# Coupled RK4 recurrence: second column half split into a top bank and a low bank, 40 products a stage, and a setup shared with ScalarE

## The diff under test

Half 1 gets two banks by kind, `g_hi1` for its top sums (w_hi by the top of tanh) and `g_low1` for its low sums; half 0 keeps one bank for both. In a stage the 8 top products of half 1 come in the first 16 with w_lo's 8 of half 0; then come 8 products of half 0 of 32 columns, and last 16 low products of half 1. That makes 40 products in place of 32. TensorE adds one to `rough_ready[1]` at the last low product, and the waits on it count both this and VectorE's closing of rough. In the setup one reduction by absolute value stands for two, the scales are published ahead of other small work, and ScalarE writes w_hi and an fp32 copy scaled by 2048 from the transposed block, from which VectorE makes w_lo in one operation.

```diff
--- before.py
+++ after.py
@@ -92,14 +92,13 @@
 
         ident = sb("ident", [P, P])
         c_nat = sb("c_nat", [P, J, N])
-        w_scaled = sb("w_scaled", [P, N])
-        w_rest = sb("w_rest", [P, N])
+        w_up = [sb(f"w_up{i}", [P, N]) for i in range(2)]
         w_hi = sb("w_hi", [P, J, N], fp16)
         w_lo = sb("w_lo", [P, J, N], fp16)
         c_top = sb("c_top", [P, 4])
         inv_s = sb("inv_s", [P, 1])
         s_up = sb("s_up", [P, 1])
-        scales = sb("scales", [P, 2])
+        scales = sb("scales", [P, 3])
         q_top = sb("q_top", [P, 1])
         q_least = sb("q_least", [P, J, B])[:, :, :]
         r_bounds = sb("r_bounds", [P, 2])
@@ -127,14 +126,14 @@
                  "yi", "rz", "rv", "q1_m", "q1_v", "q1_c", "q2_v", "q2_x", "ru", "z", "base3")
         t = {name: sb(name, [P, J, B])[:, :, :] for name in names}
 
-        g_banks = [[ps("g_ps0")], [ps("g_ps1"), ps("g_ps1_odd")]]
+        g_ps0, g_hi1, g_low1 = (ps(name)[:, 0:F] for name in ("g_ps0", "g_hi1", "g_low1"))
+        g_ps0 = g_ps0.rearrange("p (j part b) -> p j part b", j=HJ, part=2)
+        g_top = [g_ps0[:, :, 0, :], g_hi1[:, 0:HF].rearrange("p (j b) -> p j b", j=HJ)]
+        g_low = [g_ps0[:, :, 1, :], g_low1[:, 0:HF].rearrange("p (j b) -> p j b", j=HJ)]
         tf_bank, q_bank = ps("tf_ps", 2), ps("q_ps", 2)
 
         def columns(bank, at):
             return bank[:, :].rearrange("p (j c) -> p j c", j=J)[:, :, at:at + B]
-
-        def g_ps(n, h):
-            return g_banks[h][n % len(g_banks[h])][:, 0:F].rearrange("p (j part b) -> p j part b", j=HJ, part=2)
 
         tf_ps, a_ps, q_ps = columns(tf_bank, 0), columns(tf_bank, B), columns(q_bank, 0)
         xy_ps = ps("xy_ps")
@@ -147,6 +146,7 @@
         top_of_rows, top_of_all, setup_chain = sem("top_of_rows"), sem("top_of_all"), sem("setup_chain")
         weights_turned, weights_taken = sem("weights_turned"), sem("weights_taken")
         setup_turned, scales_ready = sem("setup_turned"), sem("scales_ready")
+        w_hi_ready, weights_read, bias_ready = sem("w_hi_ready"), sem("weights_read"), sem("bias_ready")
         x_in, y_stored = [sem(f"x_in{i}") for i in range(3)], [sem(f"y_stored{i}") for i in range(2)]
         x_turned, hd_ready = sem("x_turned"), sem("hd_ready")
         y_turned, y_ready = sem("y_turned"), sem("y_ready")
@@ -210,9 +210,9 @@
             pe.transpose(setup_ps[:, F:F + J], bias_nat[:, :], ident[0:J, 0:J]).then_inc(setup_turned, 1)
 
             pe.wait_ge(coupling_in, 16)
-            for k in range(J):
+            def turn_weights(k):
                 if k >= 2:
-                    pe.wait_ge(weights_taken, k - 1)
+                    pe.wait_ge(weights_read, k - 1)
                 for j in range(J):
                     last = pe.transpose(wt_ps[k % 2][:, j * P:(j + 1) * P], c_nat[:, j, k * P:(k + 1) * P], ident[:, :])
                 last.then_inc(weights_turned, 1)
@@ -234,36 +234,56 @@
                 pe.transpose(xy_ps[:, j * P:(j + 1) * P], q_all[c % 2][:, j, :, :].rearrange("p t b -> p (t b)"),
                              ident[:, :]).then_inc(y_turned, 1)
 
-            for j in range(J):
-                turn_x(0, j)
+            for k in range(J):
+                turn_weights(k)
+                if k == 1:
+                    for j in range(J):
+                        turn_x(0, j)
             pe.wait_ge(weights_taken, J)
 
-            def small(n, j, k):
-                return pe.matmul(g_ps(n, j // HJ)[:, j % HJ, 1, :], w_lo[:, k, j * P:(j + 1) * P],
-                                 t_hilo[n % 2][:, k, 0, :], start=(j % HJ == 0 and k == 0), stop=False,
-                                 skip_group_check=True)
-
-            def large(n, j, k):
-                return pe.matmul(g_ps(n, j // HJ)[:, j % HJ, :, :], w_hi[:, k, j * P:(j + 1) * P],
-                                 t_hilo[n % 2][:, k, :, :], start=False, stop=(k == J - 1), skip_group_check=True)
+            def block_of(h, kh):
+                return [(j, k) for j in range(h * HJ, (h + 1) * HJ) for k in range(kh * HJ, (kh + 1) * HJ)]
+
+            def product(out, w, rhs, j, k, first):
+                return pe.matmul(out, w[:, k, j * P:(j + 1) * P], rhs, start=first, stop=False, skip_group_check=True)
+
+            def low_of_w(n, h, kh):
+                for j, k in block_of(h, kh):
+                    last = product(g_low[h][:, j % HJ, :], w_lo, t_hilo[n % 2][:, k, 0, :], j, k, h == 0 and j == k == 0)
+                return last
+
+            def low_of_t(n, h, kh):
+                for j, k in block_of(h, kh):
+                    product(g_low[h][:, j % HJ, :], w_hi, t_hilo[n % 2][:, k, 1, :], j, k, j == HJ and k == 0)
+
+            def top(n, h, kh):
+                for j, k in block_of(h, kh):
+                    last = product(g_top[h][:, j % HJ, :], w_hi, t_hilo[n % 2][:, k, 0, :], j, k, j == HJ and k == 0)
+                return last
+
+            def top_and_low(n, h, kh):
+                for j, k in block_of(h, kh):
+                    last = product(g_ps0[:, j, :, :], w_hi, t_hilo[n % 2][:, k, :, :], j, k, False)
+                return last
 
             def couple(n):
-                for kh in range(2):
-                    pe.wait_ge(th_ready[kh], n + 1)
-                    for jh in (1, 0):
-                        if kh == 0 and jh == 0:
-                            pe.wait_ge(q_ready[jh], n + 1)
-                        for j in range(jh * HJ, (jh + 1) * HJ):
-                            for k in range(kh * HJ, (kh + 1) * HJ):
-                                small(n, j, k)
-                for jh in range(2):
-                    for kh in range(2):
-                        if jh == 0:
-                            pe.wait_ge(tl_ready[kh], n + 1)
-                        for j in range(jh * HJ, (jh + 1) * HJ):
-                            for k in range(kh * HJ, (kh + 1) * HJ):
-                                last = large(n, j, k)
-                    last.then_inc(closable[jh], 1)
+                pe.wait_ge(th_ready[0], n + 1)
+                pe.wait_ge(rough_ready[1], 2 * n + 1)
+                top(n, 1, 0)
+                pe.wait_ge(q_ready[0], n + 1)
+                low_of_w(n, 0, 0)
+                pe.wait_ge(th_ready[1], n + 1)
+                top(n, 1, 1).then_inc(closable[1], 1)
+                low_of_w(n, 0, 1)
+                pe.wait_ge(tl_ready[0], n + 1)
+                top_and_low(n, 0, 0)
+                pe.wait_ge(tl_ready[1], n + 1)
+                top_and_low(n, 0, 1).then_inc(closable[0], 1)
+                pe.wait_ge(q_ready[1], n + 1)
+                low_of_t(n, 1, 0)
+                low_of_t(n, 1, 1)
+                low_of_w(n, 1, 0)
+                low_of_w(n, 1, 1).then_inc(rough_ready[1], 1)
 
             for step in range(T):
                 c, s = divmod(step, CH)
@@ -280,13 +300,24 @@
         def _(act):
             act.preload_act_table(ACT.Tanh)
             act.wait_ge(scales_ready, 1)
-            one_over_s, s_h = act.alloc_register("one_over_s"), act.alloc_register("s_h")
+            s_h, s_h_up = act.alloc_register("s_h"), act.alloc_register("s_h_up")
+            one_over_s = act.alloc_register("one_over_s")
+            act.reg_load(s_h, scales[0:1, 1:2].bitcast(u32))
+            act.reg_load(s_h_up, scales[0:1, 2:3].bitcast(u32))
             act.reg_load(one_over_s, scales[0:1, 0:1].bitcast(u32))
-            act.reg_load(s_h, scales[0:1, 1:2].bitcast(u32))
+
+            for k in range(J):
+                act.wait_ge(weights_turned, k + 1)
+                act.activation(w_hi[:, k, :], wt_ps[k % 2], ACT.Copy, scale=s_h).then_inc(w_hi_ready, 1)
+                if k >= 2:
+                    act.wait_ge(weights_taken, k - 1)
+                act.activation(w_up[k % 2][:, :], wt_ps[k % 2], ACT.Copy, scale=s_h_up).then_inc(weights_read, 1)
 
             def take_x(c, j):
                 if j == 0:
                     act.wait_ge(x_turned, J * (c + 1))
+                    if c == 0:
+                        act.wait_ge(bias_ready, 1)
                 act.activation(hd[c % 2][:, :, j, :], xy_ps[:, j * P:(j + 1) * P].rearrange("p (t b) -> p t b", t=CH),
                                ACT.Identity, bias=bias_h[:, j:j + 1], scale=s_h).then_inc(hd_ready, 1)
 
@@ -298,7 +329,7 @@
 
             def tanhs(n, k):
                 for h in range(2):
-                    act.wait_ge(rough_ready[h], n + 1)
+                    act.wait_ge(rough_ready[h], (1 + h) * n + 1)
                     act.activation(t_hi(n, h), half(rough, h), ACT.Tanh, scale=one_over_s).then_inc(th_ready[h], 1)
                 for h in range(2):
                     act.wait_ge(q_ready[h], n + 1)
@@ -423,24 +454,23 @@
                 dve.wait_ge(setup_chain, links[0])
 
             dve.wait_ge(coupling_in, 16)
-            link(dve.tensor_reduce(c_top[:, 0:1], c_nat[:, :, :], AX.XY, ALU.max))
-            link(dve.tensor_reduce(c_top[:, 1:2], c_nat[:, :, :], AX.XY, ALU.min))
```

(33 more changed lines are left out.)

## The computation

```python
def _derivative(q, p, drive, coupling, bias):
    i_couple = jnp.tanh(q) @ coupling.T
    dq = q - q ** 3 / 3.0 - p + drive + i_couple + bias
    dp = EPSILON * (q + ALPHA - BETA * p)
    return (dq, dp)

def _rk4_step(q, p, drive, coupling, bias):   # DT = 0.01
    dq1, dp1 = _derivative(q, p, drive, coupling, bias)
    dq2, dp2 = _derivative(q + 0.5 * DT * dq1, p + 0.5 * DT * dp1, drive, coupling, bias)
    dq3, dp3 = _derivative(q + 0.5 * DT * dq2, p + 0.5 * DT * dp2, drive, coupling, bias)
    dq4, dp4 = _derivative(q + DT * dq3, p + DT * dp3, drive, coupling, bias)
    q_next = jnp.clip(q + DT / 6.0 * (dq1 + 2 * dq2 + 2 * dq3 + dq4), -CLAMP, CLAMP)
    p_next = jnp.clip(p + DT / 6.0 * (dp1 + 2 * dp2 + 2 * dp3 + dp4), -CLAMP, CLAMP)
    return (q_next, p_next)

(_, _), q_trace_tbn = jax.lax.scan(scan_fn, (q0, p0), drive_tbn)   # 256 steps
x = x + jnp.swapaxes(q_trace_tbn, 0, 1)
```

## Baseline

| | |
|---|---|
| median of 3 runs | 1587.28 us (1586.96 to 1588.1) |
| the profiled execution, its own time | 1587.33 us |
| its span in the trace | 1585.2 us |
| granted TensorE clock | 1.0 of full speed |
| busy: VectorE, TensorE, ScalarE, GpSimd | 91%, 78%, 77%, 74% |
| chain that ended last: VectorE, ScalarE, issue | 65%, 26%, 8% |
| first tanh of the first stage begins | 26.00 us |

### One profiled run, no edit

The page is one execution under the profiler, slowest core; times in us unless marked ns, Lnnn a source line. Parts: engine busy times, 40 slices in busy tenths (PEclk is TensorE's granted clock), DMA queues, the critical chain, the costliest instruction groups (busy, mean ns, idle before and its releaser), DMA issues.

```text
span 1585.2 us, 94778 instructions
## 1 busy us (share of the span) xinstructions
PE 1231.2 (78%) x33045; PEld 1050.2 (66%) x33045; DVE 1436.1 (91%) x12454; ACT 1216.3 (77%) x8065; POOL 1174.1 (74%) x3842
## 2 busy tenths in 40 slices
PE   3778877777777788777887777787877877778876
PEld 3666666666666666666666666666666666666665
DVE  7899999999999999989999999999999999999997
ACT  3777777777777777777777777777777777777776
POOL 2777777777777777777777777777777777777775
DMA  1000000000000000000000000000000000000000
GB/s 48 4 17 17 17 7 14 17 17 17 17 4 17 17 17 17 5 16 17 17 17 17 4 17 17 17 17 5 16 17 17 17 17 4 17 17 17 10 5 15
DMA packets 9753, 23.92 MB, mean 15 GB/s; under 512 B 548, under 2 KB 552, under 8 KB 9272
## 3 DMA queue, kind: packets, MB, share of 16 engines
q1 hardware_dynamic: 9272, 17.86, 4.3%
HBM read 9.47 MB, written 8.39 MB: 11 GB/s over the span
## 4 chain that ended last, share of the span: by engine, by line
DVE 65%; ACT 26%; issue 8%; DMA 0%; PE 0%; POOL 0%; DVEq 0%
ACT t_hilo L302 16%; DVE pre L504 16%; DVE t_hilo L472 12%; DVE rough L512 11%; DVE tf_ps L490 5%; ACT tf_ps L305 4%; DVE q_all L467 4%; DVE r_new L508 3%; DVE q_raw L522 3%; DVE tf_ps L487 3%; DVE y_nat L531 2%; DVE q_ps L522 2%; DVE t_lo_top L472 2%; ACT hd L290 1%; ACT q_v L297 1%
## 5 line engine op out<-in xcount | busy, mean ns | idle before, releaser
L242 PE MATMUL g_ps<-t_hilo,w_lo 128*128 128x16 f16 x12288 | 544.3, 175 | 150.2 <-ACT t_hilo L302 142.1
L302 ACT ACTIVATE t_hilo<-rough 128x32 f16<-128x32 f32 x2048 | 410.5, 227 | 257.1 <-DVE rough L512 189.9
L242 PEld LDWEIGHTS g_ps<-t_hilo,w_lo 128*128 128x128 f16 x12288 | 446.6, 104 | 227.6 <-ACT t_hilo L302 223.1
L247 PE MATMUL g_ps<-t_hilo,w_hi 128*128 128x32 f16 x12288 | 516.7, 190 | 0.5 <-DVE t_lo_top L472 0.2
L247 PEld LDWEIGHTS g_ps<-t_hilo,w_hi 128*128 128x128 f16 x12288 | 411.9, 105 | 25.9 <-DVE t_lo_top L472 0.8
L472 DVE CUSTOM_DVE_ANT_1 t_hilo<-tf_ps,t_hilo 128x32 f16<-128x32 f32 x2048 | 307.2, 188 | 100.7 <-ACT tf_ps L305 34.0
L242 PE MATMUL g_ps_odd<-t_hilo,w_lo 128*128 128x16 f16 x4096 | 250.3, 177 | 179.3 <-ACT t_hilo L302 175.2
L242 PEld LDWEIGHTS g_ps_odd<-t_hilo,w_lo 128*128 128x128 f16 x4096 | 188.7, 106 | 256.1 <-ACT t_hilo L302 256.1
L512 DVE SCALAR_TENSOR_TENSOR rough<-g_ps,pre 128x32 f32<-128x32 f32 x1536 | 269.3, 190 | 0.5
L504 DVE SCALAR_TENSOR_TENSOR pre<-tf_ps,base 128x32 f32<-128x32 f32 x1536 | 220.4, 184 | 18.3 <-DVE tf_ps L490 0.4
L413 POOL TENSOR_SCALAR r<-r_new,r_bounds 128x64 f32<-128x64 f32 x255 | 100.2, 393 | 175.8 <-DVE r_new L508 175.8
(11 more groups left out here) (83 smaller groups left out, 2502.0 us busy)
## 6 DMA issues: line engine op xcount, KB each, us to landing
x_nat<-in_x SPq DMA_DIRECT2D x32, 256.0 KB
out<-y_nat SPq DMA_DIRECT2D x32, 256.0 KB
c_nat<-in_L_cond_coupling SPq DMA_DIRECT2D x1, 1024.0 KB, 5.3
cond_nat<-in_cond SPq DMA_DIRECT2D x1, 32.0 KB, 5.0
bias_nat<-in_L_cond_bias SPq DMA_DIRECT2D x1, 2.0 KB
```

The costliest lines, as they stand in the source:

```text
L242: return pe.matmul(g_ps(n, j // HJ)[:, j % HJ, 1, :], w_lo[:, k, j * P:(j + 1) * P], t_hilo[n % 2][:, k, 0, :], start=(j % HJ == 0 and k = ...
L247: return pe.matmul(g_ps(n, j // HJ)[:, j % HJ, :, :], w_hi[:, k, j * P:(j + 1) * P], t_hilo[n % 2][:, k, :, :], start=False, stop=(k == J ...
L302: act.activation(t_hi(n, h), half(rough, h), ACT.Tanh, scale=one_over_s).then_inc(th_ready[h], 1)
```

## On the chip

New time over old: 0.9874, so faster.

The kernel after took 1567.81 us (median of 4 runs, 1565.21 to 1568.61) against 1587.22 us before: ratio 0.9874, 95% interval [0.9857, 0.9891], or 19.4 us (1.2%) faster. Its profiled span is 1565.5 us against 1585.2.

A forecast was written before the change was run, and what follows sets the result against it. It took a loop through TensorE's last products, closing rough and the second tanh to bound three of four stages. 1587.3 less 8.7 (setup) less 10 (loop) gave 1568.5 us, range 1551 to 1584.

The forecast's parts named there:

- a loop through TensorE's last products, the closing of rough and the second tanh: Stages two to four of a step: this loop sets the stage end; in the first stage VectorE's longer list hides TensorE.
- 0.23 us is removed from the loop and 0.22 added, 10 us in all: Stage loop: closing rough leaves (0.19, with 0.04 handover), eight more products cost 0.22; 0.01 to 0.02 us in 768 stages.
- the loop would run evenly: Stage loop: the sum took a gain of about 0.01 to 0.02 us over 768 stages and named no long steps.
- the setup gives 8.7 us: Setup, once: one reduction fewer and an earlier ScalarE start on the weight blocks save 8 to 9 us, 8.7 in the sum.
- the dropped reduction of 2.29 us: Setup: one reduction of 2.29 us goes, and ScalarE can start near 11.3 instead of VectorE's 16.27.
- the 4.8 estimated: Setup: ScalarE's two operations for each of four weight blocks, estimated at 0.6 us each.
- the second tanh now waits for the last low product: Stage loop: the price of the early top products, since the last low product and closing rough count on one semaphore.
- the earlier closing of q for the first half gains nothing: Stage loop: closing small, moved earlier, gains nothing behind the same tanh.
- the transposes fit: Steps with transposes of x and y: these still fit into TensorE's idle time.

## Looking back

### Why the forecast came out at the measured time, and where its terms were off

The main cause of the measured 19.4 us: in three of the four stages of a step, the closing of rough for the second half no longer stands between TensorE's last product and the second tanh. The time from that product's end to the second tanh fell from 0.263 to 0.037 us, and the product ended only 0.20 us later behind the start of VectorE's split of tanh (1.07 for 0.87 us), so each of these stages lost 0.02 to 0.025 us. Banks, order and waits alone, with the old setup, took 1572.87 us for 1587.31 (14.4 us). With the 40 products, banks and setup of the change but the closing of rough waiting for the last product again, the kernel took 1777.32 us, 209.5 over the changed one. The second cause is the setup: alone it took 1583.67 us (3.6 us).

- That a loop through TensorE's last products, the closing of rough and the second tanh sets the stage in three of four stages, and VectorE's longer list the other: borne out. The three shortened (1.650 to 1.625, 1.491 to 1.470, 1.479 to 1.454 us); the one from the second first-half tanh of a step to the third stayed at 1.400, also with eight products less, so TensorE doesn't set it.
- That 0.23 us is removed from the loop and 0.22 added, 10 us in all: the right mechanism, with a term mis-sized. Removed was 0.263 less 0.037, or 0.226. Added was 0.20: eight steps of 0.0267 are 0.213, and the last product, now of 16 columns, lasts 174 ns where one of 32 columns lasted 188. A difference of two near-equal numbers had been taken from values rounded to 0.01. The median step gained 0.079 us, 20.2 us in 256 steps, twice the 10 us forecast.
- That the loop would run evenly: missed. Three steps of the changed kernel take 7.55 to 7.96 us, 5.3 us over the median together, with TensorE's issue standing still (1.21 us in one of them). They recur at the same three steps with the new loop on the old setup, and there are none with the 33045 products of before. The traces show that each stop came behind a late packet of instructions (the numbers stand in the last section). With them and a wider scatter of ordinary steps, the mean step gained 0.051 us, or 13 us.
- That the setup gives 8.7 us: too much. The first tanh came 6.45 us earlier in the trace, and 3.6 us came through in the time of the setup alone. The term that failed is the dropped reduction of 2.29 us, which shows no saving: GpSimd's all-reduce behind it began at 11.51 and 12.30 us with one reduction (its input was there at 8.75 and 8.65) and at 12.01 and 11.58 with two, so something else holds it; what, was not tested. ScalarE began its share at 14.31 and not at 11.3: the scales were written at 12.95, and 1.36 us pass until its first operation, in which it loads three registers (1.03 us of loads). The eight operations then took 4.2 us to the first hd one, less than the 4.8 estimated.
- That the second tanh now waits for the last low product: right, but only half of what hangs on it. The closing of q and the second full tanh wait for it too. With the second tanh freed, and the closing of q about where it was but behind a second wait of VectorE, the kernel took 1594.69 us, 27 over the changed one; with eight products less, which frees both, 1522.84 us, 45 under it. So TensorE still costs the changed kernel 0.054 to 0.070 us in each of three stages.
- That the earlier closing of q for the first half gains nothing, as the full tanh follows the second tanh: right, 0.136 us between the two in both kernels. That the transposes fit: right, the median steps that hold them take 5.946 us like the rest.

So the mechanism was right, but that 1568.5 us met 1567.81 so closely is luck, through errors that cancel: 10 us too little for the shortened stages, against 7 us not foreseen in long steps and scatter, and a setup 2.2 us over the trace.

The Trainium skill, TensorE: Matmul & The Clock Gate, section Back-to-back issue gap, gives products of 1 to 64 columns an issue floor of about 25 ns. The traces agree: four products of 16 columns follow the four before at 0.107 us, 26.7 ns each, and within a group of 32 columns the median distance from start to start is 27 ns.

### What to carry to other kernels

When a stage ends with an engine's last output, list all that hangs on it; moving one consumer ahead pays if the work added in front of the rest is shorter than the consumer, and here that balance was 0.226 to 0.20 us. Such small differences have to be taken from the distances of many stages and not from one rounded row. Give a critical instruction one semaphore to wait for (two producers may count on the same one): with a second wait, which became an instruction of its own, the kernel was 57 or 27 us slower in 1024 stages, by the order of the two.

### What the runs showed of the hardware that was not expected

- A second wait takes 0.066 us from its own instruction to the start of the VectorE operation behind it. With the late event on it, the operation began 0.108 us after TensorE's last product, and 0.038 with a single wait; two kernels that differ only in the order of the two waits took 1624.52 and 1594.69 us. The Trainium skill, PSUM — Partial Sum Buffer, section Engine vs sequencer instructions, puts semaphore operations into a class of their own, executed on the sequencer; the trace agrees, in that this wait stands as an instruction that isn't the operation's.
- TensorE's issue stops for about 0.5 to 1.9 us behind the same products, numbers 3084, 21038 and 35099 of the 40960 in the stages (steps 19, 131 and 219), in every trace with 40 products a stage, except the first of them in one kernel; with 32 products a stage it never does. The packets on the instruction queue that grows with TensorE's work rise from 258 to 326. At each of these 14 stops a packet began 6.9 to 8.2 us behind the one before, where the median is 4.6 to 5.3, with 139 to 269 packets of x and output moved in between, and TensorE went on 1.4 to 1.7 us behind its end. In the one case without a stop the same packet had come 3.8 us behind the one before, with no such traffic between them. The kernel before has such intervals too (up to 9.25 us for a median of 6.1) without a stop; it takes its packets more slowly. So the traces show a late packet of instructions at each stop. That the transfers of x and output delay it is the reading that fits; no kernel was run that moves them away.
- Profiles of one kernel record a granted clock of 1.00 (2.4 GHz) in some executions and 0.504 (the lower level, 1.2 GHz) in others, without an effect on the time: the changed kernel took 1568.0 us at 0.504 and 1565.21 to 1568.61 at 1.00, and the one with the better order of the two waits 1594.35 and 1594.73 at 0.504 and 1594.64 and 1594.74 at 1.00. Groups of eight products of 16 columns lasted 0.36 us at either level. In products this small the lower level cost nothing that these rows show. The stretch from 200 to 1400 us, with the clock ahead of the DMA share, of the kernel whose closing of rough waits for the last product, and then of the changed one:

```profile
200.00:1400.00 1200.00, 986.78 (x28335) 885.94 (x28332) 991.94 (x8534) 877.68 (x5543) 805.85 (x2639) 0.50 0.05 14
```

```profile
200.00:1400.00 1200.00, 1080.85 (x32176) 980.86 (x32176) 1093.40 (x9696) 932.45 (x6298) 914.41 (x2999) 1.00 0.06 16
```
